# Two banks for the gate spreads, and part of the second layer moved into the first mixture

## The chip, the cores and the metric
The kernel runs on one core of a Trainium2 chip. The metric is the device time of one execution in microseconds; a kernel's time is the median of its runs, and one execution more is profiled. In the rows, PE is the matrix engine (PEld its weight loads), DVE the vector engine, ACT the scalar engine, POOL the general engine, SP the engine that issues most of the DMAs.

## What is computed
Two transformer layers over 2048 rows of 256 columns, each with causal attention of 16 heads and a mixture of experts. All norms, softmaxes and gates are computed in float32:

```python
x = x + attention0(layernorm(x))     # 16 heads of 16 columns, causal
x = x + mixture0(layernorm(x))       # softmax over 32 experts, top 8, summed into 8 groups;
                                     # each group is a gated MLP: silu(x Wg) * (x Wu), 96 wide, then Wd
x = x + attention1(layernorm(x))     # the same with a linear position bias (ALiBi)
x = x + mixture1(layernorm(x))       # top 2 of 8 experts, gelu, 128 wide, plus a shared expert of 256
```

## The kernel before
**Blocks.** The 2048 rows stand in four row blocks (b = 0 to 3) of 512. The kernel is one program in which each engine has its own list of instructions, written out in order, and waits on semaphores; so the order on each engine is the order in the text of its function. There are four normalizations (n = 0 to 3: before attention 0, mixture 0, attention 1, mixture 1), each done block by block: statistics on DVE (`ln_statistics`), a root on POOL (`ln_root_of`), the rows on DVE (`ln_rows`), transposes on PE (`transpose_part`, two a block), evacuation on ACT (`ln_evac_part`).

**Projections.** `project(l, b)` has six items on PE: four of queries and keys (two halves each) and two of values. ACT and DVE take queries and keys apart into three bf16 parts, POOL makes the last part (`low_parts`), and SP stores the parts to memory and loads them as stacks (`store_parts`, `load_parts`).

**Attention.** For each of four groups of four heads, a first pass finds the largest score of each row in 144 steps (`step_mm` on PE, `step_max` on DVE): row block 0 has 11 steps and one "row" step, block 1 27 and one, block 2 43 and one, block 3 59 and one. A row step transposes the maxima, POOL splits them into three bf16 parts (`split_max`) and writes them into the query stack with three DMAs; only then can the scores of that row block start. The second pass goes through 40 units per group: `scores` on PE, exponentials on ACT, `values` on PE, `output` on DVE. The order of steps and units is made by a planner (`schedule`), with assumed costs, as one list for PE; DVE, POOL and SP follow it. The first 24 steps ("early") are not in that list but run inside the projections of blocks 2 and 3, two with each item, and the steps use three banks in turn (5, 6, 7).

**Mixtures.** Per block: `hidden_mm` is the first product (in layer 0 six pairs of gate and up, in layer 1 ten), ACT applies silu or gelu, `spread` multiplies the transposed gates by a 0/1 matrix so that each row of a hidden tile gets its weight, DVE multiplies the two (`mixture`), and `down_pair` is the second product, two pairs of row tiles a block, which DVE adds to x (`add_acc`). All spreads, the logits of the next block and the transposed gates (`gate_rows`) go to one bank, `SIDE_BANK` (0):

```python
pe.wait_ge(hid_done[l], (M0 if l == 0 else E1) * b + m)      # spread m: the product m - 1 is done
pe.matmul(psum[:, SIDE_BANK, :], lhs, gT[0:ne, :], start=True, stop=True)
```

On PE a block of a mixture is: hidden products 0 and 1, the gates, then for each m spread m and hidden product m + 2 (m + 3 in layer 1), with the transposes of the next block's normalization after two of them; then the logits of the next block and the two down pairs. In block 0 the last two pairs of the attention's output projection (`out_pair`) stand before the logits. DVE takes the routing of the next block (`route`) before the additions.

**From layer 0 to layer 1.** In layer 0's mixture, normalization 2 of block b - 1 is done on DVE at the end of block b, and its transposes on PE behind the down pairs of block b. `project(1, 0)` stands behind block 2 of the mixture, `project(1, 1)` behind block 3, and then come normalization 2 of block 3 and `project(1, 2)` and `project(1, 3)` with the early steps. In layer 0's load stage, normalization 0 of blocks 2 and 3 stands on DVE behind the projections of blocks 0 and 1.

## Time and profile before

| | |
|---|---|
| median of 3 runs | 1402.87 us (1398.38 to 1407.25) |
| the profiled execution | 1405.89 us |
| its span, first to last instruction | 1404.1 us |
| load stage and first projections | 0 to 75 us |
| attention 0 | 75 to 537 us |
| mixture 0, with two projections of layer 1 | 537 to 726 us |
| last projections of layer 1 | 726 to 761 us |
| attention 1 | 761 to 1220 us |
| mixture 1 | 1220 to 1404 us |

Times in rows are microseconds from the start of the span unless marked ns. A row of a timeline has start, length, engine, line, operation, output and input with their shapes, and the number of instructions merged in it; in brackets is how long the engine stood idle before, and what released it. PEclk is the clock granted to PE, as a share of full speed.

### The profile page before, as it was taken

The page shows a single profiled execution, that of the slowest core. Times are in us where ns is not written, and L with a number is a line of the kernel's source. Part 1 is how long each engine was busy: PE and PEld are TensorE (multiplying, and loading weights), DVE is VectorE, ACT ScalarE, POOL GpSimd, SP SyncE. Part 2 cuts the span into 40 slices and gives each one's busy share as a digit, 9 for nine tenths or more (in the row PEclk, how much of TensorE's full clock was granted, in tenths as well). Part 3 has the DMA queues.
Part 4 walks back from the last instruction along what each step waited for, and adds up shares of the span by engine and source line. Part 5 has one row for each costly group of instructions (what it writes and reads, how often), then busy time and mean ns, then how long its engine had stood idle before and what let it go on. Part 6 is the DMA issues. An engine that isn't in the chain of part 4 may idle for free.

```text
span 1404.1 us, 20003 instructions
## 1 busy us (share of the span) xinstructions
PE 1338.7 (95%) x7768; PEld 602.9 (43%) x7768; DVE 1019.4 (73%) x2093; ACT 664.0 (47%) x826; POOL 218.8 (16%) x362
## 2 busy tenths in 40 slices
PE   6899999999999999999999999999999999999998
PEld 4433334333333344656465333433333333465565
DVE  5699889898889624445358998998898892386655
ACT  3334465666666663121324355566566667522121
POOL 3411411211111100000123105102102201100000
PEclk9989899999999999999999999999999999999999
DMA  6551026005000000100226210450060000100000
GB/s 180 147 129 27 1 51 121 5 5 91 13 5 9 5 4 5 42 1 1 68 76 146 66 28 5 99 92 6 15 101 6 1 12 5 35 1 15 15 16 16
DMA packets 39705, 58.53 MB, mean 42 GB/s; under 512 B 11848, under 2 KB 30536, under 8 KB 39368
## 3 DMA queue, kind: packets, MB, share of 16 engines
q1 hardware_dynamic: 35002, 52.66, 16.5%
q0 software_dynamic: 4608, 4.60, 1.3%
q8 instruction: 61, 1.00, 0.3%
q14 instruction: 34, 0.28, 0.1%
HBM read 37.96 MB, written 14.68 MB: 37 GB/s over the span
## 4 chain that ended last, share of the span: by engine, by line
PE 84%; DVE 12%; issue 1%; ACT 1%; POOL 1%; DMA 1%; DVEq 0%; POOLq 0%
PE psum L862 19%; PE psum L830 17%; PE psum L846 16%; PE psum L950 9%; PE psum L930 6%; DVE mx L1099 6%; PE psum L938 3%; PE psum L788 3%; PE psum L881 2%; PE psum L850 2%; PE psum L796 2%; PE psum L834 2%; DVE area L1116 1%; PE psum L894 1%; DVE work L1248 1%
## 5 line engine op out<-in xcount | busy, mean ns | idle before, releaser
L1099 DVE TENSOR_REDUCE mx<-psum 128x1 f32<-128x512 f32 (+3 forms) x1120 | 680.0, 667 | 58.0 <-PE psum L830 32.7
L700 ACT ACTIVATE work<-psum 128x1024 f32<-128x1024 f32 (+3 forms) x640 | 541.8, 893 | 379.2 <-PE psum L846 239.1
L830 PE MATMUL psum<-k_stack,q_stack 108*128 108x512 bf16 (+7 forms) x1280 | 389.8, 360 | 14.7 <-DVE mx L1099 13.4
L846 PE MATMUL psum<-q_stack,k_stack 99*128 99x512 bf16 (+7 forms) x1280 | 347.9, 353 | 1.7 <-ACT work L700 1.3
L862 PE MATMUL psum<-work,v_all 128*17 128x512 f32 (+3 forms) x2560 | 297.4, 537 | 6.8 <-DVE area L1116 6.1
L830 PEld LDWEIGHTS psum<-k_stack,q_stack 96*128 96x128 bf16 (+1 forms) x1280 | 115.3, 99 | 296.8 <-DVE mx L1099 235.9
L846 PEld LDWEIGHTS psum<-q_stack,k_stack 99*128 99x128 bf16 (+1 forms) x1280 | 118.4, 99 | 147.1 <-ACT work L700 60.3
L950 PE MATMUL psum<-w_mix,work 128*128 128x256 f32 x512 | 122.2, 403 | 1.8 <-DVE work L1248 1.8
L950 PEld LDWEIGHTS psum<-w_mix,work 128*128 128x128 f32 x512 | 103.4, 203 | 18.2 <-DVE work L1248 2.4
L834 PE MATMUL psum<-tri,ident_bf 128*128 128x128 bf16 x512 | 102.0, 225 | 0.0
L850 PE MATMUL psum<-ident_bf,tri 128*128 128x128 bf16 x512 | 99.1, 219 | 0.0
L1138 DVE TENSOR_TENSOR xs<-psum,xs 128x512 f32<-128x512 f32 x32 | 22.1, 691 | 94.6 <-PE psum L881 47.5
L930 PE MATMUL psum<-xT,w_mix 128*128 128x512 f32 x192 | 87.9, 603 | 1.2 <-DVE work L1239 1.2
L862 PEld LDWEIGHTS psum<-work,v_all 128*17 128x17 f32 x2560 | 42.5, 95 | 100.6 <-issue 57.8
L588 POOL TENSOR_TENSOR area<-area,zeros 16x128 bf16<-16x128 f32 x32 | 14.2, 444 | 438.3 <-DVE area L1110 438.3
L938 PE MATMUL psum<-xT,w_mix 128*128 128x512 f32 x160 | 79.6, 625 | 0.0
L1248 DVE TENSOR_TENSOR work<-psum,work 128x512 f32<-128x512 f32 x56 | 38.6, 690 | 49.6 <-PE psum L917 49.3
L570 POOL TENSOR_TENSOR rstd<-lnt,neg_half 128x4 f32<-128x4 f32 x16 | 16.3, 1017 | 305.0 <-DVE lnt L1045 305.0
L788 PE MATMUL psum<-xT,w_attn 128*128 128x512 f32 x128 | 62.9, 629 | 0.7 <-ACT xT L651 0.7
L721 ACT ACTIVATE work<-psum,cols 128x512 f32<-128x512 f32 x32 | 22.0, 687 | 85.6 <-DVE work L1248 44.5
L1222 DVE SCALAR_TENSOR_TENSOR xs<-q_stack,rt,xs 128x256 f32<-128x256 f32 x128 | 60.9, 519 | 1.0
L607 POOL DMA_DIRECT2D xT<-area x32 | 18.1, 566 | 275.5 <-DVE area L1127 275.5
(109 smaller groups left out, 926.8 us busy)
## 6 DMA issues: line engine op xcount, KB each, us to landing
q_parts<-work SPq DMA_DIRECT2D x32, 192.0 KB, 2.7
k_parts<-work SPq DMA_DIRECT2D x32, 192.0 KB, 3.1
xT<-area POOLq DMA_DIRECT2D x32, 128.0 KB, 2.5
q_stack<-q_parts SPq DMA_DIRECT2D x16, 192.0 KB, 3.2
k_stack<-k_parts SPq DMA_DIRECT2D x16, 192.0 KB, 3.7
q_stack<-q_parts SPq DMA_DIRECT2D x4, 768.0 KB, 9.4
k_stack<-k_parts SPq DMA_DIRECT2D x4, 768.0 KB, 18.2
xs<-x SPq DMA_DIRECT2D x4, 512.0 KB, 7.7
```

The costliest lines, as they stand in the source:

```text
L700: act.activation(probs[:, (2 * k + hh) % 4, :, 0:w], psum[:, 2 * hh:2 * hh + 2, 0:w], ACT.Exp).then_inc(at_exp[l], 1)
L788: last = pe.matmul(psum[:, bank, :], w_attn[:, which, k, m * P:(m + 1) * P], xT[:, k, b * TB:(b + 1) * TB], start=(k == 0), stop=(k == KD ...
L830: last = pe.matmul(dst, q_stack[0:KA[l], par, i // TPB, h0 + h, i % TPB * P:(i % TPB + 1) * P], k_stack[0:KA[l], par, s0 // TB, h0 + h, s0 ...
L834: last = pe.matmul(dst[:, w - P:w], ident_bf[:, :], tri[:, :], start=False, stop=True)
L846: last = pe.matmul(psum[:, h, 0:w], k_stack[0:KB[l], grp % 2, j // TPB, h, j % TPB * P:(j % TPB + 1) * P], q_stack[0:KB[l], grp % 2, b, h, ...
L850: last = pe.matmul(psum[:, h, 0:P], tri[:, :], ident_bf[:, :], start=False, stop=True)
L862: last = pe.matmul(psum[32 * h:32 * h + HD + 1, O_BANK, TB - w:TB], v_all[:, j, G * grp + h, :], probs[:, (2 * k + h // 2) % 4, h % 2, 0:w ...
L930: last = pe.matmul(psum[:, HID_BANKS[2 * (n % 2) + s], :], w[:, k, m * P:(m + 1) * P], xb(k), start=(k == 0), stop=(k == KD - 1))
L938: last = pe.matmul(psum[:, HID_BANKS[n % 4], :], w, xb(k), start=(k == 0), stop=(k == KD - 1))
L950: last = pe.matmul(dst, hidden[:, m, c0:c0 + P], w[:, m, :], start=(m == 0), stop=(m == mm - 1))
L1099: V.tensor_reduce(mx[:, h0:h0 + nh, i, s0 // TB], slot[:, 0:nh * w].rearrange("p (h c) -> p h c", h=nh), AX.X, ALU.max).then_inc(a_max[l], 1)
L1222: V.scalar_tensor_tensor(row, b2_rows[:, e, :], rt[:, 5, q, e:e + 1], row, ALU.mult, ALU.add).then_inc(b2_add, 1)
```

## The change
- Spread m goes to bank 0 for even m and to bank 5 for odd m, and waits for product m - 2 in place of m - 1; spread 1 also waits until bank 5 has been added. The logits wait for one product less. The two late out pairs of block 0 stand behind the logits and the last product.
- From block 1 on the gates are transposed behind hidden product 0 in place of 1.
- In mixture 0, normalization 2 of block b - 1 runs on DVE among the products of block b, and both of its transposes stand around the logits; `project(1, 0)` stands behind block 1, `project(1, 1)` behind block 2.
- Early steps become a table by stage. Layer 0 keeps 24, in other places. Layer 1 gets 38: 4 and 8 inside the hidden products of blocks 2 and 3 (bank 6), 5 inside the down pairs of block 3 (bank 0), 21 in the projections of blocks 2 and 3. The planner is run once for each layer.
- Statistics and rows of normalizations stand between projection items (layer 0: blocks 2 and 3; layer 1: block 3). `ln_rows` has one small operation less.

```diff
+SPREAD_BANKS = (SIDE_BANK, ACC_BANKS[0])
...
-PER_ITEM = 2
-EARLY = PER_ITEM * 2 * PJ_ITEMS
...
+EARLY_STAGES = (
+    {("items", 2): (0, 0, 3, 3, 3, 2), ("items", 3): (3, 2, 2, 2, 2, 2)},
+    {("loop", 2): (0, 0, 1, 1, 1, 1), ("loop", 3): (0, 0, 2, 2, 2, 2), ("down", 3): (3, 2),
+     ("items", 2): (0, 0, 3, 3, 3, 3), ("items", 3): (2, 2, 2, 1, 1, 1)},
+)
...
+LOOP_STEPS = early_steps(1, "down", 3, 0).start
+DOWN_STEPS = early_steps(1, "items", 2, 0).start
+LOOP_BANK = 6
...
+def step_bank(l, n):
+
+    if l == 1 and n < DOWN_STEPS:
+        return LOOP_BANK if n < LOOP_STEPS else SIDE_BANK
+    return A_BANKS[n % 3]
...
+NEXT_LN_AFTER = {1: (2, 3), 2: (2, 3), 3: (0, 1)}
...
                 else:
                     ln_root_of(1, 1)
                     ln_root_of(1, 2)
                     ln_root_of(2, 0)
+                    low_parts(1, 0)
                     ln_root_of(1, 3)
+                    early_rows(1, "loop", 2)
                     ln_root_of(2, 1)
...
             def step_mm(l, n):
...
-                slot = psum[:, A_BANKS[n % 3], :]
+                slot = psum[:, step_bank(l, n), :]
                 par = grp % 2
-                if n >= 3:
-                    pe.wait_ge(a_max[l], n - 2)
+                before = same_bank(l, n)
+                if before is not None:
+                    pe.wait_ge(a_max[l], before + 1)
...
             def logits(l, b):
                 pe.wait_ge(ln_xT[2 * l + 1], KD * (b + 1))
                 if b:
-                    pe.wait_ge(hid_done[l], (M0 if l == 0 else E1) * b)
+                    pe.wait_ge(hid_done[l], (M0 if l == 0 else E1) * b - 1)
...
                 if m == 0:
                     pe.wait_ge(side_free[l], GATE_ITEMS[l] * (b + 1))
+                elif m == 1:
+                    before = ("down", 2 * (b - 1)) if b else ("out", EARLY_OUTS - 2)
+                    pe.wait_ge(x_add[l], ACC_ORDER.index(before) + 1)
                 else:
-                    pe.wait_ge(hid_done[l], (M0 if l == 0 else E1) * b + m)
+                    pe.wait_ge(hid_done[l], (M0 if l == 0 else E1) * b + m - 1)
...
-                pe.matmul(psum[:, SIDE_BANK, :], lhs, gT[0:ne, :], start=True, stop=True).then_inc(side_mm[l], 1)
+                pe.matmul(psum[:, SPREAD_BANKS[m % 2], :], lhs, gT[0:ne, :], start=True, stop=True).then_inc(side_mm[l], 1)
...
             def hidden_mm(l, b, m):
...
+                    steps = list(early_steps(1, "loop", b, m))
                     for s, w in enumerate((gate_w, up_w)):
                         for k in range(KD):
                             last = pe.matmul(psum[:, HID_BANKS[2 * (n % 2) + s], :], w[:, k, m * P:(m + 1) * P], xb(k),
                                              start=(k == 0), stop=(k == KD - 1))
+                        if s == 0 and steps:
+                            step_mm(1, steps[0])
...
                         last = pe.matmul(dst, hidden[:, m, c0:c0 + P], w[:, m, :], start=(m == 0), stop=(m == mm - 1))
+                        if steps and (q * mm + m) % 4 == 3 and q * mm + m + 1 < 2 * mm:
+                            step_mm(1, steps.pop(0))
...
                     hidden_mm(l, b, 0)
-                    if l == 0 and b == 2:
-                        transpose_part(2, 0, 1)
+                    if b:
+                        gate_rows(l, b)
                     hidden_mm(l, b, 1)
-                    gate_rows(l, b)
+                    if b == 0:
+                        gate_rows(l, b)
...
+                    if l == 0 and b:
+                        transpose_part(2, b - 1, 0)
                     if b + 1 < NB:
-                        if b == 0:
-                            out_pair(l, EARLY_OUTS)
-                            out_pair(l, EARLY_OUTS + 1)
                         logits(l, b + 1)
+                    if l == 0 and b:
+                        transpose_part(2, b - 1, 1)
                     pe.wait_ge(hid_done[l], me * (b + 1))
+                    if b == 0:
+                        out_pair(l, EARLY_OUTS)
+                        out_pair(l, EARLY_OUTS + 1)
...
                     down_pair(l, b, 0)
                     down_pair(l, b, 1)
-                    if l == 0 and b:
-                        transpose_part(2, b - 1, 0)
-                        if b >= 2:
-                            for n in range(PJ_ITEMS):
-                                project(1, b - 2, n)
-                                if n == 0:
-                                    transpose_part(2, b - 1, 1)
+                    if l == 0 and 0 < b < NB - 1:
+                        for n in range(PJ_ITEMS):
+                            project(1, b - 1, n)
...
+                    if beside is not None and n == 1:
+                        if l == 0:
+                            ln_statistics(0, beside)
+                        else:
+                            ln_rows(2, beside)
+                    if beside is not None and n == 3 and l == 0:
+                        ln_rows(0, beside)
...
                         dve.wait_ge(hid_up[0], q + 1)
+                        if m + 1 < M0:
+                            for n in early_steps(1, "loop", b, m + 1):
+                                step_max(1, n)
...
-                    if l == 0 and b:
-                        layer_norm(2, b - 1)
-                    add_acc(l, "down", 2 * b)
-                    add_acc(l, "down", 2 * b + 1)
-                    if l == 0 and b >= 2:
-                        project(1, b - 2)
+                    for s in range(2):
+                        steps = list(early_steps(1, "down", b, s)) if l == 0 else []
+                        for n in steps[0:2]:
+                            step_max(1, n)
+                        add_acc(l, "down", 2 * b + s)
+                        if l == 0 and b == NB - 1:
+                            ln_moments(2, b, s)
+                        for n in steps[2:]:
+                            step_max(1, n)
+                    if l == 0 and b == NB - 1:
+                        ln_variance(2, b)
+                    elif l == 0 and b:
+                        project(1, b - 1)
```

## Rows read from the trace of the kernel before

**Rows 1.** Page, part 1: busy time, share of the span, instructions.
```profile
PE 1338.7 (95%) x7768; PEld 602.9 (43%) x7768; DVE 1019.4 (73%) x2093; ACT 664.0 (47%) x826; POOL 218.8 (16%) x362
```

**Rows 2.** The span and the mean granted clock of the core.
```profile
core 0: 1404.1 us, clock 0.972
```

**Rows 3.** Busy time by stage: length, PE, PEld, DVE, ACT, POOL, PEclk, DMA, GB/s.
```profile
582.00:623.00 41.00, 38.23 (x135) 23.07 (x134) 20.97 (x73) 6.15 (x10) 2.01 (x2) 0.96 0.00 1
726.00:761.00 35.00, 30.81 (x133) 17.47 (x131) 25.91 (x54) 12.34 (x19) 14.23 (x18) 0.95 0.59 152
761.00:800.00 39.00, 36.00 (x223) 13.45 (x223) 35.22 (x62) 16.59 (x20) 4.22 (x9) 0.91 0.48 105
```

**Rows 4.** Timeline of PE at the end of mixture 0's block 1.
```profile
607.46 0.39 PE L917 MATMUL psum<-gT,spread 96*128 96x512 bf16 x1 [0.86 <-DVE work L1248]
608.87 1.94 PE L894 MATMUL psum<-cols,xT 128*128 128x32 f32 x16 [1.02 <-DVE work L1248]
```

**Rows 5.** Timeline of PE at the start of the same block.
```profile
589.98 0.39 PE L917 MATMUL psum<-gT,spread 96*128 96x512 bf16 x1 [0.58 <-DVE gT L1233]
590.66 3.67 PE L930 MATMUL psum<-xT,w_mix 128*128 128x512 f32 x8 [0.30 <-DVE work L1239]
```

**Rows 6.** Busy time in four short stretches, columns as in rows 3.
```profile
36.00:40.00 4.00, 2.36 (x8) 2.09 (x9) 1.04 (x2) 1.71 (x3) 2.27 (x2) 0.66 0.91 251
609.50:614.50 5.00, 5.00 (x22) 4.22 (x22) 3.00 (x20) 0.31 (x1) 0.00 (x0) 0.66 0.02 3
651.00:658.50 7.50, 7.50 (x26) 6.33 (x26) 4.90 (x26) 0.31 (x1) 0.00 (x0) 0.55 0.00 0
...
1296.50:1301.00 4.50, 4.50 (x14) 3.61 (x14) 4.32 (x11) 0.00 (x0) 0.00 (x0) 0.62 0.02 5
```

**Rows 7.** Timeline of PE in mixture 1's block 1.
```profile
1284.47 0.38 PE L917 MATMUL psum<-gT,spread 24*128 24x512 bf16 x1 [0.33 <-DVE work L1248]
...
1293.80 1.92 PE L894 MATMUL psum<-cols,xT 128*128 128x8 f32 x16 [0.94 <-DVE work L1248]
```

**Rows 8.** Timeline of PE in the load stage.
```profile
37.64 1.12 PE L764 MATMUL psum<-ident,area 128*128 128x128 f32 x4 [2.51 <-ACT xT L651]
...
48.65 0.34 PE L830 MATMUL psum<-k_stack,q_stack 96*128 96x384 bf16 x1 [2.51 <-DVE mx L1099]
```

**Rows 9.** Busy time in layer 1's first projection, columns as rows 3.
```profile
666.00:677.00 11.00, 11.00 (x41) 6.74 (x40) 4.38 (x6) 6.85 (x11) 4.11 (x4) 1.00 0.24 59
```

**Rows 10.** Timeline of PE: two steps between items of a projection.
```profile
748.50 0.60 PE L830 MATMUL psum<-k_stack,q_stack 108*128 108x512 bf16 x2
```

**Rows 11.** The page's part 6: DMA issues, KB each, median us to landing.
```profile
k_stack<-k_parts SPq DMA_DIRECT2D x16, 192.0 KB, 3.7
```

**Rows 12.** Timeline of PE from the third projection to row block 1.
```profile
726.07 1.88 PE L788 MATMUL psum<-xT,w_attn 128*128 128x512 f32 x4
...
733.38 0.34 PE L830 MATMUL psum<-k_stack,q_stack 108*128 108x384 bf16 x1 [2.51 <-DVE mx L1099]
...
781.08 1.03 PE L846 MATMUL psum<-q_stack,k_stack 111*128 111x512 bf16 x2
```

**Rows 13.** Timeline of ACT and DVE in that stretch.
```profile
727.99 0.69 ACT L667 ACTIVATE work<-psum,cols 128x512 bf16<-128x512 f32 x1 [2.93 <-PE psum L788]
...
730.48 0.16 DVE L1056 TENSOR_TENSOR lnt<-lnt,rstd 128x4 f32<-128x4 f32 x1
730.68 1.38 DVE L1065 TENSOR_SCALAR area<-xs,mv,lnt 128x256 f32<-128x256 f32 x4
731.97 0.74 DVE L1081 SCALAR_TENSOR_TENSOR qk_r<-psum,cols,work 128x512 f32<-128x512 f32 x1
...
760.51 6.13 DVE L1099 TENSOR_REDUCE mx<-psum 128x2 f32<-128x512 f32 x11
...
771.83 10.26 DVE L1099 TENSOR_REDUCE mx<-psum 128x1 f32<-128x512 f32 x17
```

**Rows 14.** The chain that ended last, before row block 1's scores.
```profile
775.71 5.32 DMA q_stack<-area
```

More of the change, by code:

```diff
@@ L798, in project @@
                 last.then_inc(pj_mm[l], 1)
-                for step in early_steps(b, n):
+                for step in early_steps(l, "items", b, n):
                     step_mm(l, step)
@@ L939, in hidden_mm @@
                 last.then_inc(hid_mm[l], 1)
+                if l == 0:
+                    for step in steps[1:]:
+                        step_mm(1, step)
             def down_pair(l, b, s):
```

147 lines of the change are left out of this document (91 added, 56 removed).

## Prediction

> **What bounds the kernel now.** I read the busy line of the page first. PE shows as busy for 95% of the span and DVE for 73% [rows 1], so the kernel looks like a PE kernel with room on DVE. 
>
> The table of busy time by stage says who limits where [rows 3]. In a block of the first mixture DVE works 21 of 41 us; between the layers it works 26 of 35, and at the head of the second attention 35 of 39, with PE's clock at 0.91. So the mixtures have DVE time to spare, and the head of the second attention has none. The timelines then show what PE stands for:
> - At the end of a block of the first mixture the last spread waits 0.86 us for the product before it, and the logits 1.02 us for the last product [rows 4]. Blocks 1 and 2 have both, block 3 has the 0.86 and a 0.93 before its down projection, block 0 the 0.86.
> - At the start of each block PE waits 0.58 and 0.30 us around the copy of the gates [rows 5].
> - After the first kind of wait the clock falls: 0.66 over 5 us, then 0.55 over 7.5 us a block later [rows 6]. The loss is length x (1 - clock): 1.7 and 3.4 us. Block 3 and two blocks of the second mixture fall like the first of these, and so does the load stage (0.66 over 4 us). Waits of about 1 us with wide matmuls behind them, as in rows 5, were followed by none.
> - In the second mixture the fifth spread of a block waits 0.33 us, the sixth about as long, and the logits 0.94 us [rows 7].
>
> **The change part by part.** The sum is made against the profiled run, 1405.9 us (span 1404.1 and 1.8 around it), which lies 3.0 us above the median of the three shown.
>
> *A. Load stage of layer 0.* Normalizations 2 and 3 move into the projections of blocks 0 and 1. Now PE waits 2.51 us for the evacuation of a transpose, behind which a normalization had delayed DVE and so ACT, loses 4 x 0.34 = 1.4 us to the clock, and waits 2.51 us more for the first reduction, behind the other normalization [rows 6, 8]. DVE now does the same work between projection items; ACT still evacuates only after all of its items, so I leave 1.1 us of the first wait. Against it, one V bank comes free later: 0.5 us. Sum 1.4 + 1.4 + 2.5 - 0.5 = **-4.8**. Layer 0 keeps 24 early steps, so nothing else shifts there; the planner only swaps a few of the first steps with scores.
>
> *B. First mixture, what goes.* For blocks 1 to 3 the gates are transposed before the second hidden product, which then covers their copy: 3 x 0.88 = 2.6. The last two spreads go out back to back, and two transposes and the logits cover the last product. I leave 0.4 us, for the evacuation that the transposes wait for: 1.5 in each of blocks 1 and 2. Block 3 has no logits for cover: 0.6. In block 0 the pairs that covered the product move behind it: 0.2. The falls after blocks 1 and 2 go (1.7 + 3.4); block 3's stays. Sum 2.6 + 3.0 + 0.6 + 0.2 + 5.1 = **-11.5**.
>
> *C. First mixture, what comes in.* A second projection: 11.0 us for one with two transposes [rows 9], of which 0.9 is the transposes, so 10.1. One pair of transposes more before the end: 0.9. The stage table puts 4 + 8 + 5 = 17 steps here (the title counts 18), at most 0.30 us of PE each, since two take 0.60 [rows 10]: 5.1. The five in the down projections share one bank, so a step waits for DVE to reduce the one before: 0.7. Sum +16.8, so the last down projection ends 5.3 us later than now; but the projection that stood behind it, with two transposes 11.0, is gone from there. Net **+5.8** for the path, and the third projection starts 5.7 us earlier than now (-11.5 + 5.8). On DVE the 17 steps cost 17 x 0.6 = 10 us, spread over two blocks that have about 20 us idle each; normalizations were in these blocks already. In block 2 an item then has about 4.05 us of DVE work where it carries a normalization half, against 3.43 + 0.2 + 0.3 = 3.9 of PE [rows 5, 10]; products are one to two items ahead, so I cost that at nothing, and at 0.3 us an item (2 us) if the lead is gone. The first step waits for its block's stacks, with the rest of the hidden products queued behind it on PE. Stores and loads follow the last low part, POOL's four come through in the projection, and a load lands in 3.7 us [rows 11], while PE has two and a half hidden products, 8.6 us, to do first. No other transfer uses the queue then, so: nothing, at most 3 us. The row split goes to POOL, idle there. The odd spreads' new wait is for an addition done some ten us earlier: nothing.
>
> *D. From the second layer's third projection to the first scores of row block 1.* Now 726.07 to 781.08, 55.0 us [rows 12]. DVE takes normalization 3 first and PE waits 2.51 us; then 24 steps go through, two with each item, and the rest of 57 follow with DVE back to back: 11 in 6.13 us, 17 in 10.26 [rows 13]. The planner, followed through with 24 and with 38 early steps, puts steps 0 to 56 before these scores in both cases and gives the same order behind them. So what the change is worth in attention is how much sooner this point comes, and all of the rest shifts. After: the first item reaches DVE 2.65 us after PE starts (ACT 727.99 + 0.69); 12 items x 0.66 = 7.9; the second half of the normalization 2.0 (three small operations of 0.2 and 1.38; the statistics lie in the first wait); steps 17 to 38, 22 x 0.60 = 13.2; row step 39 about 1.0; steps 40 to 53 8.4, and three more steps on PE 1: 36.2 us, and an estimated 3 of waits for PE between the items: 39 [rows 13]. The other way there is the row split: by the same terms step 39 is done at 29.8; from its copy to the start of its DMA is 3.9 (771.83 to 775.71), and that DMA took 5.32 us beside the stack loads [rows 13, 14], which are issued at that point again: 39 too, and 2 or 3 less if it lands sooner. I take 40, as either may slip, with 37 and 47 for the ends: 55 - 40 = **-15**.
>
> *E. Second mixture.* The two spreads no longer wait: 2 x 0.33 in each of three blocks, 2.0. In blocks 1 and 2 the logits go out at once (0.94) and the fall behind them goes (4.5 x 0.38 = 1.7): 5.3. Block 3 ends as now. Sum **-7.3**.
>
> *The rest.* One small operation less in each normalization, mostly hidden: nothing. What is late next is DVE at the head of the second attention, as now.
>
> Total: -4.8 - 11.5 + 5.8 - 15 - 7.3 = -32.8. 1405.9 - 32.8 = 1373.1, and 3.0 less for the median: **1370 us**.
>
> **The rivals.**
> *The clock falls stay.* The waits go, but the ends of blocks become a row of transposes, spreads and logits without one wide matmul. Logits behind the out pairs in block 0 brought no fall, which is for the forecast; the fall at 1296.5 came after a single wait of 0.94 and logits [rows 6, 7], which is against it. Then 1.7 + 3.4 + 2 x 1.7 are not gained: 1378.
> *The head of the second attention stays long.* If the steps in the projections wait for each other (three banks, three steps an item) D is 47: 1377.
> *The second bank buys nothing.* The spreads wait for products, and these for DVE's order (reductions and normalization rows stand before them); then a free bank only moves the wait to the next spread. Without E, without two times 0.86 and without the falls of blocks 1 and 2: 7.3 + 1.7 + 5.1 = 14, so 1384. Against it, in rows 7 the spread waits for the product just before, and the one two back was done. The Trainium skill, "TensorE: Matmul & The Clock Gate", section "HAM oscillation — how this bites in real kernels", reports a kernel in which double-buffering PSUM gave no further gain; by that this rival would be the forecast. In this trace the waits are there, so I give it little.
> *Slower.* The clock on the mixtures' wide stages: if PE, fed in small pieces between waits for the single step bank, is held at 1.2 GHz through blocks 2 and 3 of the first mixture and behind. Each us there costs 0.5 us; it cancels the gain from 66 us more at the lower level than the 79 now, and at 95 more the kernel is 1% slower, about 1417.
>
> **How the numbers follow.** Forecast 0.52, at 1370, give or take 7 (D's range, the 2 and 3 us of C, and run scatter: the runs shown reach 4.5 us to either side). Clock 0.18, attention head 0.13, second bank 0.08; several of these at once, within 1% of before, 0.06; slower 0.03. Low 1358 is D at 37, block 3's fall gone (1.7) and the steps at two thirds of their price (2.4), with scatter of 4.5; high 1386 takes in the first three rivals. About 1%, 14 us, is what runs that spread like these can tell from no change.
>
> **What would show it.** In the profile after: no wait above 0.5 us at the logits and last spreads of blocks 1 and 2 in both mixtures; clock 1.00 over their down projections; the second layer's block 0 projected behind block 1's down projection; the third projection starting about 6 us earlier, relative to the mixture's start, than 726 is now; 40 us from there to the first scores of row block 1; identical attention behind. Wrong would be: PE waiting at the steps inside the hidden products, DVE's products falling behind in block 2, or a fall of the clock at each block's end.

## The result and the profile after

The changed kernel takes 1388.11 us, the median of seven runs (1384.1 to 1390.71), against 1402.87 before: a ratio of 0.9891, 95% interval 0.987 to 0.9913. It is 1.1% faster. The forecast was 1370, with a range from 1358 to 1386: the direction held, the gain is under half of the one forecast, and the time lies outside the range.

Busy time of the changed kernel, and its span with the mean granted clock [rows 1, 2]:

```profile
PE 1328.3 (96%) x7768; PEld 597.9 (43%) x7768; DVE 1024.6 (74%) x2077; ACT 664.4 (48%) x826; POOL 219.1 (16%) x362
core 0: 1386.3 us, clock 0.976
```

PE is 10.4 us less busy and 7.4 us less idle. The two profiled runs lie 17.8 us apart in span, the medians 14.8, because the profiled run of before is 3.0 us above its median. To see where the 17.8 came from I read five starts off PE's timeline in both traces: the first scores of attention 0, the first hidden product of mixture 0, the third projection of layer 1, the first scores of row block 1 in attention 1, and the first hidden product of mixture 1. The stretches between them, in us, with the prediction's letters; the kernels of the experiments stand in the same table, each from its own profiled run:

| kernel | to first scores (A) | attention 0 | mixture 0 (B, C) | head of attention 1 (D) | rest of attention 1 | mixture 1 (E) | span |
|---|---|---|---|---|---|---|---|
| before | 75.7 | 463.9 | 186.5 | 55.0 | 440.5 | 182.5 | 1404.1 |
| changed | 77.9 | 466.6 | 177.6 | 44.5 | 440.4 | 179.3 | 1386.3 |
| split_first | 74.3 | 464.1 | 177.6 | 44.1 | 439.6 | 177.3 | 1377.0 |
| load_undone | 77.0 | 463.2 | 177.6 | 44.6 | 440.4 | 179.3 | 1382.0 |
| one_bank | 77.9 | 467.2 | 188.5 | 43.7 | 440.1 | 186.1 | 1403.6 |
| no_mix_steps | 77.7 | 466.3 | 171.3 | 53.7 | 440.8 | 179.4 | 1389.2 |
| banks_alone | 75.5 | 462.5 | 177.3 | 54.7 | 440.5 | 179.3 | 1390.0 |
| port_free | 73.2 | 462.5 | 177.6 | 41.0 | 440.3 | 179.3 | 1373.9 |
| wide_last | 73.8 | 463.8 | 177.6 | 45.3 | 441.9 | 175.2 | 1377.6 |
| port_wide | 72.7 | 464.7 | 177.6 | 41.1 | 440.5 | 175.2 | 1371.8 |
| hold_late | 74.7 | 464.5 | 177.6 | 44.2 | 440.6 | 179.3 | 1381.0 |
| hold_all | 74.0 | 463.1 | 177.6 | 41.9 | 441.7 | 175.2 | 1373.4 |
| loads_later | 73.0 | 464.7 | 177.6 | 40.8 | 439.7 | 174.8 | 1370.6 |

From before to changed: A with attention 0 +4.9 (forecast -4.8), mixture 0 -9.0 (forecast -5.7), D -10.5 (-15), rest -0.1, E -3.1 (-7.3). Three terms are short by 9.7, 4.5 and 4.2 us, one is better by 3.3. Rows whose kernels are alike in a stage show how far it scatters: port_free and port_wide take 462.5 and 464.7 in attention 0; one_bank, the changed kernel, split_first and wide_last take 43.7 to 45.3 in D.

**Load stage.** PE's timeline before, then in the changed kernel: where the first scores began at 75.66 without a wait, PE now stands idle for a transfer.

```profile
75.66 0.38 PE L846 MATMUL psum<-q_stack,k_stack 99*128 99x512 bf16 x1
```

```profile
60.09 0.27 PE L861 MATMUL psum<-ident,nmax 128*16 128x128 f32 x1 [1.78 <-DVE nmax L1183]
...
77.86 0.61 PE L895 MATMUL psum<-q_stack,k_stack 99*128 99x512 bf16 x1 [4.50 <-DMA q_stack<-area]
```

The row step itself comes at 60.09, as before (60.16). What moved is POOL's part of it. POOL's timeline before, then after:

```profile
60.83 0.45 POOL L588 TENSOR_TENSOR area<-area,zeros 16x128 bf16<-16x128 f32 x1 [4.19 <-DVE area L1110]
...
65.72 1.15 POOL L577 TENSOR_TENSOR work<-qk_r,work 128x512 bf16<-128x512 f32 x1 [0.45 <-ACT work L672]
```

```profile
68.40 2.27 POOL L605 TENSOR_TENSOR work<-qk_r,work 128x512 bf16<-128x512 f32 x2 [1.25 <-ACT work L713]
70.63 0.44 POOL L616 TENSOR_TENSOR area<-area,zeros 16x128 bf16<-16x128 f32 x1
...
73.42 1.66 POOL L628 DMA_DIRECT2D q_stack<-area  x3 [0.31 <-POOL area L624]
```

Before, POOL split the maxima ahead of the four low parts of the fourth projection; now it splits them behind those parts, 9.8 us later. The row step is step 11. Two steps an item put it in the third projection, the new table in the first item of the fourth; and POOL's text takes all low parts of a projection before its row steps.

The second thing to see in the load stage is DVE beside POOL. The timeline of all engines of the changed kernel, with the normalization between projection items:

```profile
37.00 0.14 DVE L1123 TENSOR_TENSOR lnt<-rstd 128x4 f32<-128x4 f32 x1
37.16 2.27 POOL L605 TENSOR_TENSOR work<-qk_r,work 128x512 bf16<-128x512 f32 x2 [0.30 <-ACT work L713]
37.18 1.15 DVE L1125 SCALAR_TENSOR_TENSOR lnt<-lnt 128x4 f32<-128x4 f32 x1
...
38.37 1.08 DVE L1127 SCALAR_TENSOR_TENSOR lnt<-lnt,rstd 128x4 f32<-128x4 f32 x1
```

Operations on 128x4 elements, 0.16 us in [rows 13], take 1.15 and 1.08: each ends where one of POOL's two operations of 1.15 ends. PE then waits for DVE's copies of the values, which free a V bank and stand on DVE behind these operations:

```profile
27.87 7.10 PE L829 MATMUL psum<-xT,w_attn 128*128 128x512 f32 x16 [2.31 <-DVE v_all L1157]
...
41.62 5.39 PE L829 MATMUL psum<-xT,w_attn 128*128 128x512 f32 x12 [0.95 <-DVE v_all L1157]
```

Of the two waits of 2.51 in [rows 8] the one for the reduction is gone, and the one for the transpose is 1.14, as reckoned.

**Mixture 0.** PE's timeline at the end of block 1, which answers to [rows 4]; the two spreads are one row, the waits of 0.86 and 1.02 are one of 0.40:

```profile
609.67 0.60 PE L969 MATMUL psum<-gT,spread 96*128 96x512 bf16 x2
610.66 0.63 PE L805 MATMUL psum<-ident,xn 128*128 128x128 f32 x4 [0.40 <-ACT xT L692]
611.13 1.87 PE L943 MATMUL psum<-cols,xT 128*128 128x32 f32 x16
...
613.31 10.53 PE L1011 MATMUL psum<-w_mix,work 128*128 128x256 f32 x48
```

In block 0, where the out pairs no longer stand ahead of the logits, the logits wait 0.73 in place of the last spread's 0.86, and PEclk stays at 1.00 behind them (566 to 582 us):

```profile
571.35 1.94 PE L943 MATMUL psum<-cols,xT 128*128 128x32 f32 x16 [0.73 <-DVE work L1329]
```

**Clock.** Stretches of the changed kernel, columns as in [rows 3, 6]: the end of block 1 in mixture 0 at full clock, the head of attention 1, two block ends of mixture 1 at half clock, and the time behind the wait of 4.50:

```profile
609.30:613.30 4.00, 3.60 (x31) 3.13 (x30) 2.44 (x5) 1.68 (x3) 0.00 (x0) 1.00 0.01 4
722.00:766.50 44.50, 40.10 (x190) 21.23 (x188) 36.61 (x67) 17.65 (x27) 14.10 (x17) 0.96 0.55 127
1233.50:1238.50 5.00, 5.00 (x17) 4.13 (x17) 0.69 (x1) 0.07 (x1) 0.00 (x0) 0.66 0.00 2
1322.00:1327.00 5.00, 5.00 (x22) 4.23 (x22) 4.82 (x13) 1.06 (x1) 0.00 (x0) 0.66 0.01 3
77.00:84.50 7.50, 6.64 (x29) 3.33 (x29) 2.85 (x6) 3.31 (x4) 0.00 (x0) 0.54 0.69 191
```

**Mixture 1.** The spreads wait no more. The logits still wait: 0.37 in blocks 1 and 2 in place of 0.94 [rows 7], and 0.37 in block 0, where they stood behind the out pairs before and went out without a wait and without a fall (PEclk 1.00 from 1250 to 1260 us). Block 0 before, then blocks 0 and 1 now:

```profile
1250.33 1.85 PE L894 MATMUL psum<-cols,xT 128*128 128x8 f32 x16
```

```profile
1231.75 1.95 PE L943 MATMUL psum<-cols,xT 128*128 128x8 f32 x16 [0.37 <-ACT xT L692]
...
1279.06 1.95 PE L943 MATMUL psum<-cols,xT 128*128 128x8 f32 x16 [0.37 <-ACT xT L692]
```

They wait for another thing now: no longer for a product, but for ACT's evacuation of the second transpose of the next block, which PE made only one spread earlier. Half clock follows in blocks 0 and 2, not in block 1; before it followed in blocks 1 and 2, so there are as many falls as there were.

**Head of attention 1.** PE's timeline, to set beside [rows 12]: a wait of 2.38 for the first reductions remains, and the scores of row block 1 wait for the split's transfer. DVE's timeline behind it shows what stands ahead of those reductions: the rows of the normalization, slow beside POOL here, too.

```profile
722.02 5.31 PE L829 MATMUL psum<-xT,w_attn 128*128 128x512 f32 x12
...
732.08 0.39 PE L879 MATMUL psum<-k_stack,q_stack 108*128 108x512 bf16 x1 [2.38 <-DVE mx L1177]
...
766.56 0.85 PE L895 MATMUL psum<-q_stack,k_stack 111*128 111x512 bf16 x2 [0.36 <-DMA q_stack<-area]
```

```profile
726.38 0.75 DVE L1152 SCALAR_TENSOR_TENSOR qk_r<-psum,cols,work 128x512 f32<-128x512 f32 x1 [0.97 <-ACT work L708]
727.04 1.07 DVE L1123 TENSOR_TENSOR lnt<-rstd 128x4 f32<-128x4 f32 x1
...
728.55 2.22 DVE L1136 TENSOR_SCALAR area<-xs,mv,lnt 128x256 f32<-128x256 f32 x4
```

### The profile page after: what moved, and what is told of

Its sections match the earlier page's. It is cut to its first block, busy times and chain, and to the rows that moved or that the text cites. A ratio compares the mean times of both kernels' runs of the same rounds, so it can differ in the third digit from the quotient of the medians.

```text
span 1386.3 us, 19989 instructions
## 1 busy us (share of the span) xinstructions
PE 1328.3 (96%) x7768; PEld 597.9 (43%) x7768; DVE 1024.6 (74%) x2077; ACT 664.4 (48%) x826; POOL 219.1 (16%) x362
## 4 chain that ended last, share of the span: by engine, by line
PE 85%; DVE 10%; ACT 2%; issue 1%; DMA 1%; POOL 1%; DVEq 0%; POOLq 0%
PE psum L911 19%; PE psum L879 17%; PE psum L895 16%; PE psum L1011 8%; DVE mx L1177 6%; PE psum L983 6%; PE psum L993 6%; PE psum L829 3%; PE psum L930 2%; PE psum L883 2%; PE psum L899 2%; PE psum L837 1%; DVE area L1194 1%; PE psum L943 1%; PE psum L805 1%
## 5 line engine op out<-in xcount | busy, mean ns | idle before, releaser
L879 PE MATMUL psum<-k_stack,q_stack 108*128 108x512 bf16 (+7 forms) x1280 | 389.7, 360 | 12.0 <-DVE mx L1177 10.5
L1011 PE MATMUL psum<-w_mix,work 128*128 128x256 f32 x512 | 114.7, 384 | 1.0 <-DVE work L1329 0.9
L1011 PEld LDWEIGHTS psum<-w_mix,work 128*128 128x128 f32 x512 | 97.9, 192 | 15.1 <-DVE work L1329 1.5
L829 PE MATMUL psum<-xT,w_attn 128*128 128x512 f32 x128 | 59.7, 610 | 3.9 <-DVE v_all L1157 3.3
L883 PEld LDWEIGHTS psum<-tri,ident_bf 128*128 128x128 bf16 x512 | 51.9, 101 | 18.2 <-issue 6.0
```

The source lines that it names most:

```text
L829: last = pe.matmul(psum[:, bank, :], w_attn[:, which, k, m * P:(m + 1) * P], xT[:, k, b * TB:(b + 1) * TB], start=(k == 0), stop=(k == KD ...
L879: last = pe.matmul(dst, q_stack[0:KA[l], par, i // TPB, h0 + h, i % TPB * P:(i % TPB + 1) * P], k_stack[0:KA[l], par, s0 // TB, h0 + h, s0 ...
L883: last = pe.matmul(dst[:, w - P:w], ident_bf[:, :], tri[:, :], start=False, stop=True)
L1011: last = pe.matmul(dst, hidden[:, m, c0:c0 + P], w[:, m, :], start=(m == 0), stop=(m == mm - 1))
```

## The experiments

The theory after the two traces: the queue on POOL cost the load stage some 7 us; POOL's operations and the place of the normalizations held DVE up there and at the head of attention 1; in mixture 1 a short wait ahead of the logits still brought the clock down. The rival for the whole: the new bank is worth little and the rest is chance falls of the clock.

**1. split_first: POOL's split back ahead.**

```diff
-                    for b in range(2, NB):
-                        low_parts(0, b)
-                        early_rows(0, "items", b)
+                    low_parts(0, 2)
+                    early_rows(0, "items", 2)
+                    early_rows(0, "items", 3)
+                    low_parts(0, 3)
```

> The changed kernel with one thing put back: on POOL the split of row block 0's maxima (layer 0) stands ahead of the low parts of the fourth projection, no longer behind them. Theory 1 (queue): in the changed kernel the first scores come at 77.86 us, 4.50 us after PE had nothing else, because POOL began the split at 70.63 and not, as before, at 60.83. Then the first scores come at 73 to 74 us here, the half clock at 77 to 84 us goes, the first hidden product of mixture 0 comes 4.5 to 8 us earlier than 544.4, and the time is 1380 to 1384. Rival (DVE): the normalizations between the items are what holds the load stage, and the steps in front of the scores are late for that reason; then the scores wait for something else at the same place, and the time stays at 1388.

Measured: 1381.65 (ratio to before 0.9852, 0.9812 to 0.9892). In its timelines POOL splits before the low parts, and the first scores start with no wait for a transfer:

```profile
61.12 0.44 POOL L616 TENSOR_TENSOR area<-area,zeros 16x128 bf16<-16x128 f32 x1 [7.24 <-DVE area L1189]
...
65.58 2.28 POOL L605 TENSOR_TENSOR work<-qk_r,work 128x512 bf16<-128x512 f32 x2
...
74.33 0.38 PE L896 MATMUL psum<-q_stack,k_stack 99*128 99x512 bf16 x1
```

The first hidden product of mixture 0 comes at 538.4 in place of 544.4: 6.0 us for four lines of POOL's text. Two more profiles on either side agree: 537.6 and 539.2 with this load stage (wide_last, hold_late), 544.0 and 545.1 with the late split (no_mix_steps, one_bank). The queue is shown.

**2. load_undone: the load stage as it was.** Two steps an item, normalizations 2 and 3 behind the projections, POOL as before.

```diff
-    {("items", 2): (0, 0, 3, 3, 3, 2), ("items", 3): (3, 2, 2, 2, 2, 2)},
+    {("items", 2): (2, 2, 2, 2, 2, 2), ("items", 3): (2, 2, 2, 2, 2, 2)},
...
-                        project(0, b, b + 2)
+                        project(0, b)
+                        layer_norm(0, b + 2)
```

> The changed kernel with the load stage of layer 0 as it was: two early steps with each item, normalizations 2 and 3 behind the projections of blocks 0 and 1, POOL in its old order. If the load stage of the change is a loss as a whole (my reading of the two traces: first hidden product of mixture 0 at 539.5 before, 544.4 after): 539.5 here, and 1383 for the time. If the 4.9 us between the traces are chance falls of the clock: 1388. If only the split on POOL is to blame and the rest of the load stage's change gains the 4.8 us of the prediction, this run is slower than the one with the split ahead, by about 5 us.

Measured: 1380.56 (0.9837, 0.9797 to 0.9877), no slower than with the split ahead. So moving the normalizations, as the change does it, was worth nothing that these medians can tell; the gain of 4.8 in step A did not come even without the queue. The profiled run, 1383.82, is the slowest of the four: PEclk is 0.76 to 0.90 from 36 to 55 us, and the 77.0 in the table has that in it.

**3. one_bank: the second bank taken away.**

```diff
-SPREAD_BANKS = (SIDE_BANK, ACC_BANKS[0])
+SPREAD_BANKS = (SIDE_BANK, SIDE_BANK)
...
-                    pe.wait_ge(hid_done[l], (M0 if l == 0 else E1) * b + m - 1)
+                    pe.wait_ge(hid_done[l], (M0 if l == 0 else E1) * b + m)
```

(and the logits behind all products again)

> The changed kernel with all spreads in one bank again, each behind the product before it, and the logits behind all products; everything else as changed. Theory: the second bank is worth the waits of the timelines of before, 0.86 at the last spread of each block and the part of the logits' wait that the spare bank hides (about 0.6) in mixture 0, and 0.33 twice a block and 0.57 at the logits in mixture 1: 4 x 0.9 + 3 x 0.6 + 2.8 = 8 us, so 1396; with falls of the clock back at the ends of the blocks up to 1403. Rival of the prediction (the second bank buys nothing, a wait only moves on): 1388.

Measured: 1402.29, ratio to before 1.0001 (0.9977 to 1.0025). Without the bank the whole change gains nothing; in the changed kernel the bank is worth 14 us by the medians, near the top of what was expected. The profiled run lies 3.1 us above its median. PE's timeline at the ends of blocks 0 and 1 of mixture 0:

```profile
571.80 0.39 PE L966 MATMUL psum<-gT,spread 96*128 96x512 bf16 x1 [0.85 <-DVE work L1326]
573.21 1.94 PE L943 MATMUL psum<-cols,xT 128*128 128x32 f32 x16 [1.02 <-DVE work L1326]
...
614.45 0.39 PE L966 MATMUL psum<-gT,spread 96*128 96x512 bf16 x1 [0.85 <-DVE work L1326]
...
615.86 2.94 PE L943 MATMUL psum<-cols,xT 128*128 128x32 f32 x16 [0.58 <-DVE work L1326]
```

and the stretches behind these and behind block 2's end:

```profile
575.00:580.00 5.00, 5.00 (x18) 4.11 (x17) 0.69 (x1) 0.00 (x0) 0.00 (x0) 0.66 0.00 0
616.00:624.00 8.00, 8.00 (x32) 7.14 (x33) 2.45 (x17) 2.71 (x4) 0.00 (x0) 0.57 0.00 0
671.00:675.00 4.00, 4.00 (x14) 3.25 (x12) 1.79 (x15) 2.19 (x3) 0.00 (x0) 0.57 0.01 4
```

Length x (1 - clock) gives 1.7, 3.4 and 1.7 us: 6.8 of the 11 us by which mixture 0 is longer is clock; PE's waits in that stretch sum to 7.6 against 3.8 in the changed kernel, which is the rest.

**4. no_mix_steps: no early steps in mixture 0,** 24 of them in the projections.

```diff
-    {("loop", 2): (0, 0, 1, 1, 1, 1), ("loop", 3): (0, 0, 2, 2, 2, 2), ("down", 3): (3, 2),
-     ("items", 2): (0, 0, 3, 3, 3, 3), ("items", 3): (2, 2, 2, 1, 1, 1)},
+    {("loop", 2): (0, 0, 0, 0, 0, 0), ("loop", 3): (0, 0, 0, 0, 0, 0), ("down", 3): (0, 0),
+     ("items", 2): (0, 0, 3, 3, 3, 3), ("items", 3): (2, 2, 2, 2, 2, 2)},
```

> The changed kernel without early steps in mixture 0: 24 early steps, all inside the projections of blocks 2 and 3. By the terms of the prediction the mixture ends 5.8 us sooner (17 steps x 0.30 and 0.7 of waits) and the stretch from the third projection to the first scores of row block 1, 44.5 us in the changed kernel, is 14 x 0.60 = 8.4 us longer, 53: 2.6 us slower, 1391. If the steps in the mixture cost PE more than that (waits at their single bank): faster than 1388, down to 1385. If the head of attention 1 is not set by the steps at all: 44 to 45 for that stretch and 1382.

Measured: 1391.23 (0.9927, 0.9902 to 0.9953). Mixture 0 is 6.3 us shorter (forecast 5.8), the head of attention 1 9.2 longer (forecast 8.4): 2.9 us for the steps in the mixture. Both terms of the prediction stand.

**5. port_free: normalizations and POOL kept apart** (with the split ahead).

```diff
-                        low_parts(0, b, 0, 2)
+                        low_parts(0, b, 0, 1)
                         ln_root_of(0, b + 2)
+                        low_parts(0, b, 1, 2)
+                        pool.wait_ge(ln_xn[0], TPB * (b + 3))
                         low_parts(0, b, 2, 4)
...
+                    if beside is not None and n == 0 and l == 1:
+                        ln_rows(2, beside)
```

> The changed kernel with POOL's split ahead (as in the run with the split ahead, 1381.7 us; first scores at 74.33 us, third projection to first scores of row block 1 in 44.1 us), and with normalizations and POOL kept apart: in the load stage POOL takes the last two low parts of blocks 0 and 1 only when the normalization's rows are made, in layer 1 DVE makes the rows behind the first item and not the second. Theory (POOL holds DVE up): in the changed kernel DVE's operations on a 128x4 tile, 0.16 us before, took 1.08 to 1.16 us where a POOL operation ran; then they take 0.16 here, DVE is free 1.9 us earlier in each of blocks 0 and 1, the first scores come at 71 to 73 and the second stretch takes 42 to 43.5: 1377 to 1380. Rival (POOL's delay only moves the wait to the stores of the parts): first scores at 74 or later and 1381 or more.

Measured: 1376.15 (0.9829, 0.98 to 0.9858), 5.5 us under split_first. POOL takes the root one low part sooner here, too, so the gain in the load stage is that of both. DVE's timeline of this run; the same two operations as above:

```profile
37.56 0.16 DVE L1128 SCALAR_TENSOR_TENSOR lnt<-lnt 128x4 f32<-128x4 f32 x1
37.75 0.16 DVE L1130 SCALAR_TENSOR_TENSOR lnt<-lnt,rstd 128x4 f32<-128x4 f32 x1
```

The first scores come 1.2 us sooner, less than expected, and D falls from 44.1 to 41.0, more than expected. Only the second edit, the rows behind the first item, lies in D. Runs 8 and 9 ask whether POOL beside the rows counts there, or their place.

**6. wide_last: a wide product in front of mixture 1's logits** (with the split ahead).

```diff
-                    if l == 1:
-                        hidden_mm(l, b, 2)
-
-                        ahead = 3
```

> The kernel with the split ahead (1381.7 us), and in mixture 1 the hidden products two ahead of the spreads and not three, so that the last hidden product stands between the last two spreads, right in front of the logits. In the changed kernel the logits of mixture 1 wait 0.37 us for a product, and one or two of the three block ends with logits fall to half clock for 3.4 us, in each profile at other ends. Theory 1 (the wait before a row of narrow matmuls brings the fall): the wait is covered by 2 us of wide matmuls, no fall, mixture 1 takes 174 to 176 us in place of 177.3 to 179.3, and the time is 1378 to 1380. Theory 2 (the row of logits by itself brings it): falls as before at one or two ends, 177 to 179, and 1381. Rival (two ahead is too short): spreads wait for gelu or for DVE early in a block, and mixture 1 takes over 180.

Measured: 1379.30 (0.9842). PE's timeline at the end of block 0 and the clock at the three block ends:

```profile
1225.15 0.39 PE L970 MATMUL psum<-gT,spread 24*128 24x512 bf16 x1
1225.46 1.98 PE L994 MATMUL psum<-xT,w_mix 128*128 128x512 f32 x4
1227.28 1.85 PE L944 MATMUL psum<-cols,xT 128*128 128x8 f32 x16
```

```profile
1222.00:1238.00 16.00, 16.00 (x74) 11.88 (x73) 9.72 (x22) 3.89 (x6) 0.00 (x0) 1.00 0.00 1
1268.00:1284.00 16.00, 16.00 (x76) 12.48 (x76) 13.98 (x53) 5.09 (x7) 0.00 (x0) 1.00 0.01 2
1313.00:1329.00 16.00, 16.00 (x81) 13.73 (x80) 12.53 (x49) 3.46 (x4) 0.00 (x0) 1.00 0.00 1
```

No wait in front of the logits, no fall at any end, and mixture 1 takes 175.2, as in all four profiles with this edit (174.8 to 175.2). Without it, seven profiles with two banks show 177.3 to 179.4. The wait that is gone was for ACT's evacuation, not for a product, and the wide product stands behind the last spread. Theory 2 is refuted: the logits by themselves bring no fall. Theory 1 is borne out in mixture 1, but not shown as a rule: the edit takes the wait away and puts 2 us of wide matmuls in its place, both at once. And a wait in front of the logits is not enough for a fall. In mixture 0 the logits of block 0 wait 0.73 in all eleven profiles with two banks, those of blocks 1 and 2 as long in banks_alone, and no fall follows any of these thirteen. What sets mixture 1 apart is open.

**7. port_wide: 5 and 6 together.**

> Both edits of the two runs beside it in one kernel: POOL kept apart from the normalizations, and the last hidden product in front of the logits. They lie in different stages, so each stage should take what it takes alone, and the gains over the kernel with the split ahead (1381.7) add: 1374 to 1379 if both theories hold, 1381 if both rivals do.

Measured: 1373.56 (0.9813, 0.9786 to 0.984). The gains add: 1381.65 - 5.5 - 2.35 = 1373.8.

**8. hold_late: POOL waits, the rows stay where the change has them.**

```diff
+                        if b == 2:
+                            pool.wait_ge(ln_xn[2], TPB * NB)
                         low_parts(1, b)
```

> The kernel with the split ahead (third projection to first scores of row block 1 in 44.1 us), and in layer 1 POOL takes the low parts of block 2 only when normalization 3's rows are made; the rows stay behind the second item. There two of DVE's operations last 1.07 and about 1.2 us where they take 0.16 and 0.40 by themselves. Theory 1 (POOL's operation in the way): both take their own time here, the rows are ready 1.7 us sooner, but the low parts start only then and the third item's cut waits for the first of them: it comes 0.5 us sooner at best, the stretch takes 43 to 44. Theory 2 (the place of the rows in DVE's list is what counts, since in the run with rows behind the first item DVE fills a wait of 1.0 us with them): rows sooner by nothing, stretch 44 to 45.5.

Measured: 1380.94, D 44.2. DVE's timeline:

```profile
721.84 0.15 DVE L1126 TENSOR_TENSOR lnt<-rstd 128x4 f32<-128x4 f32 x1
...
722.43 1.38 DVE L1139 TENSOR_SCALAR area<-xs,mv,lnt 128x256 f32<-128x256 f32 x4
725.16 0.75 DVE L1155 SCALAR_TENSOR_TENSOR qk_r<-psum,cols,work 128x512 f32<-128x512 f32 x1 [1.34 <-POOL work L605]
```

In split_first these two rows take 1.07 and 2.22. They are short now, and DVE waits 1.34 for the low part instead. What POOL's operations cost DVE there is real, but D is as long without it.

**9. hold_all: the same in the fastest kernel so far,** the wait of run 8 put into port_wide.

> The fastest kernel so far (POOL's split ahead, normalizations and POOL kept apart, last hidden product in front of the logits: 1373.6 us, that stretch 41.1), and in layer 1, too, POOL waits with the low parts of block 2 until the rows are made behind the first item. Theory 1: one row operation that lasted 1.3 us beside POOL takes 0.40 here, the stretch takes 40.1 to 40.6, the time is 1372.5 to 1373.5. Theory 2: 41 and 1373.6 or more, because the low parts and the stores behind them come later by what the rows gain.

Measured: 1374.16, D 41.9. Both numbers lie with theory 2, but close: D is 0.2 us above theory 1's range in run 8, and 0.8 longer here than in port_wide, which is within what D scatters by. So the two runs only exclude that keeping POOL away gains much in D. That the place of the rows counts is shown by port_free: there the four rows still take 2.31 beside POOL, and D is 3.1 us shorter than in split_first. Behind the first item they fill a wait of 0.97 that DVE has anyway, the first reduction comes 7.5 us behind the third projection's start and not 9.3, and PE waits 0.51 and not 2.38.

**10. banks_alone: the kernel before with the two banks** and nothing moved but block 0's out pairs.

```diff
+SPREAD_BANKS = (SIDE_BANK, ACC_BANKS[0])
...
-                    pe.wait_ge(hid_done[l], (M0 if l == 0 else E1) * b)
+                    pe.wait_ge(hid_done[l], (M0 if l == 0 else E1) * b - 1)
...
-                    pe.wait_ge(hid_done[l], (M0 if l == 0 else E1) * b + m)
+                    pe.wait_ge(hid_done[l], (M0 if l == 0 else E1) * b + m - 1)
```

> The kernel before with the two banks for the spreads alone: the logits wait for one product less, and block 0's late out pairs stand behind the logits, as the change has it; nothing is moved in load stage, projections, normalizations and steps. Theory (each bank saves its waits wherever the rest stands): in mixture 0 the four waits of 0.86 at the last spread go and most of the logits' 1.02, in mixture 1 3 us of waits, with some of the seven falls: 8 to 14 us, 1389 to 1394, what the run with one bank lost. Rival: the second bank pays only together with the transposes that the change puts around the logits; here the wait for the last product comes back in front of the down pairs, and the time is 1396 to 1403.

Measured: 1393.12 (0.9955, 0.9936 to 0.9973; runs from 1391.4 to 1400.7). In the profiled run mixture 0 is 9.2 us shorter than before and mixture 1 3.1. The banks alone make mixture 0 as short as in the changed kernel, which has 17 steps more in it; the head of attention 1 stays at 54.7. Of the 9.2 us, 6.8 are the three falls of [rows 6] and block 3, which are gone; PE's waits sum to 7.6 in place of 9.9. The rival is right in block 3 alone, where PE waits 1.96 in front of the down pairs (before, 0.86 at the last spread and 0.93 there). By the medians the banks are worth 7 us (4 to 9 by the interval), less than the 12 of the two mixtures in the profiles. Those lie at opposite ends of their scatter: that of before 5.5 us above the median of the 17 runs taken beside this kernel's, this one 1.4 under its own. What parts upper and lower runs of one kernel is open.

**11. loads_later: the second group's stacks loaded later** (on port_wide).

```diff
                 if l == 1:
+                    sp.wait_ge(a_row[1][1], 48)
                     load_places(1)
```

> The kernel of 1373.6 us (split ahead, normalizations and POOL apart, last hidden product in front of the logits; third projection to first scores of row block 1 in 41.1 us), and in layer 1 SP begins the loads of the second group's stacks only when row block 1's split has landed. There the split's last transfer takes 6.2 us beside those loads, and the scores start the moment it lands. Theory 1 (the transfer is the bound): it lands in 2 to 3 us and the stretch takes 37 to 38. Theory 2 (two ends in one place: the row maxima on DVE, which PE takes in front of these scores, are done only 0.5 us before the transfer lands): the transfer gets as fast, and the stretch takes 40.3 to 40.9. Theory 3 (the transfer is slow for another reason than those loads): 6 us and 41.

Measured: 1372.38 (0.9796, 0.9768 to 0.9823), the lowest median, though its 1.2 us under port_wide are not clear of the scatter, and D 40.8. PE's timeline: it waits for DVE up to the scores, and for no transfer.

```profile
754.07 0.39 PE L883 MATMUL psum<-k_stack,q_stack 108*128 108x512 bf16 x1 [0.35 <-DVE mx L1176]
...
755.86 0.39 PE L883 MATMUL psum<-k_stack,q_stack 108*128 108x512 bf16 x1 [0.21 <-DVE mx L1176]
756.09 0.60 PE L899 MATMUL psum<-q_stack,k_stack 111*128 111x512 bf16 x2
```

Two ends in one place, as theory 2 has it: the transfer has landed 3 us before the scores, and these start only 0.3 us sooner, behind the reductions.

## Why the prediction was wrong, point by point

**A, the step that failed.** "Layer 0 keeps 24 early steps, so nothing else shifts there" is false. Their number stays, but row step 11 moved from the third projection to the fourth, and on POOL that is a move behind four low parts. Forecast -4.8, measured +4.9; the order on POOL alone is 6.0 of the 9.7 (run 1). The rest: "DVE now does the same work between projection items" counted DVE's operations at the durations they have when POOL is idle. Between items POOL makes low parts, and three operations of 0.16 took 1.1 each in each of two blocks. So the term "one V bank comes free later: 0.5 us" was too small: PE's waits for that copy are 2.31 and 0.95 in the changed kernel, and 1.23 and none in port_wide, where POOL keeps away. The Trainium skill, "SBUF — State Buffer", section "Who interferes with whom", bears on this: a DVE instruction with two inputs in SBUF contends with a GpSimd (here POOL) instruction that reads SBUF, and one in a mode that uses both ports contends with GpSimd so that whoever comes first has them for the whole instruction. The trace agrees, by the 1.15 and 1.08 above, and by the reductions out of PSUM, which take 0.68 beside POOL and alone. With the order on POOL and the contention both mended the first scores come at 72.7 to 74.0, 1.7 to 3.0 us sooner than before, not 4.8: in port_wide PE still waits 2.30 for the evacuation behind ACT's items, of which I had left 1.1.

**B and C, right in mechanism, gain too small.** -9.0 for -5.7. Block 3's fall, which I kept (1.7), went too: no profile with two banks shows half clock at a block end of mixture 0. The steps in the mixture cost 6.3 for 5.8. Of the remaining 2.1, 0.8 is at the starts of blocks 1 to 3: from hidden product 0 to the product behind the first spread each takes 7.37 us in place of 8.52 (without the transposes that stood there in block 2), 1.15 less where I reckoned 0.88. The rest I can't assign to single waits.

**D, the size.** 44.5 for 40, inside the ends I gave (37 and 47). The half normalization was counted at 2.0 and takes 3.6 where it stands, behind DVE's wait of 0.97 for the second item; PE then waits 2.38, and a fall follows (3.4 us at half clock, 1.7 lost). In the terms of the sum, step 39 comes to its copy 33.9 us behind the third projection's start, not 29.8; from there to the transfer it is 4.2 (3.9), and the transfer takes 6.45 (5.32). With the rows behind the first item the copy comes at 30.6 (port_free) and the scores at 41.0 and 41.1, near what was reckoned. That both ends, DVE's steps and the split's transfer, fall together at "39 too" was right (run 11).

**E, the half that failed.** "In blocks 1 and 2 the logits go out at once (0.94) and the fall behind them goes." The product is out of the way, as reckoned, but the logits then wait 0.37 for the evacuation of a transpose that stands one spread ahead of them; I had allowed for that in mixture 0 (0.4) and not here. And behind that wait one or two of the three ends still fall. Block 0 I had put at nothing, though the change takes the out pairs away from in front of its logits, and I had counted the logits behind those pairs, which brought no fall, in the forecast's favour: block 0 got a wait of 0.37 and a fall. So the falls are two as before, and what is gained is the spreads (2.0) and 2 x 0.57 - 0.37 at the logits: 2.8 of the measured 3.1. With a wide product in front of the logits (run 6) mixture 1 takes 175.2: 7.3 less than before, the sum of step E, but by an edit that the change does not have.

**The rivals.** "The clock falls stay" came true in mixture 1 and not in mixture 0. "The attention head stays long" came half true. "The second bank buys nothing" is refuted by runs 3 and 10. The Trainium skill, "TensorE: Matmul & The Clock Gate", section "HAM oscillation — how this bites in real kernels", reports no further gain from PSUM double-buffering in another kernel. Here the measurement differs: the second bank was worth 14 us in the changed kernel and 4 to 9 alone, and over half of it was clock (10.2 of the 17.8 us that the two mixtures differ by between the profiles of run 3 and the changed kernel). None of the three contained a queue on POOL, and that is why 1386 was too low an upper end: without the queue the time is 1381.7 (run 1). The low end has a slip that changes little: a third of the steps' price of 5.8 is 1.9, not 2.4.

Added up: 9.7 (A) + 4.5 (D) + 4.2 (E) - 3.3 (B, C) = 15.1 us short of the forecast in the profiled run, 17.8 gained for 32.8. With the POOL order, the two places of the normalizations and the logits mended, the change gives 1373.6, and 1372.4 with the later loads, against 1402.9. That is 2 to 4 us above the forecast's 1370, and by edits that the forecast did not contain.

## What to carry to other kernels

When steps are dealt out anew, follow the one with a special tail (here the row step) through every queue, also where their number is unchanged: the table kept 24 steps and moved one of them 10 us back on POOL. A short wait is not priced by its length alone: look at the clock behind it. Waits of 0.4 to 1 us in front of narrow matmuls were followed by up to 3.4 us lost to the clock at some block ends and by nothing at others (0.73 in mixture 0), and in mixture 1 the same gap filled with one wide product cost nothing. When what covered a wait is moved, as the out pairs of block 0 were, price the place that it leaves. Before small operations move into another stage, look at what the neighbour engine does there.

## What was unexpected of the hardware

- Falls of the clock at the same place come and go between kernels that are the same there: with a wait of 0.37 at three block ends of mixture 1, the profiles show half clock at ends 0 and 2, at 1 alone, at 0 and 1. Mixture 1 then takes about 179.3 or 177.3; with the wide product in its place 174.8 to 175.2. In mixture 0 waits of 0.73 in front of the logits were followed by no fall in eleven profiles.
- The normalization's small operations on DVE, which read only from SBUF, lasted until POOL's operation beside them ended: 0.16 became 1.07 to 1.16, a row operation of 0.40 became 1.25 (one of four in the row of 2.22). Operations that read PSUM (reductions, 0.68), and the statistics (1.40 for four), did not change.
- The split's last transfer of 4 KB, 1.6 us in the median of the changed kernel, took 5.3 to 7.2 us beside the stack loads in the nine profiles whose chain shows it, and at most 3 without them (in loads_later it had landed when SP went on).
